# Score tiles between the halves of the row mask, and value products in four parts at three places

**Profile.** How to read it: one execution, slowest core, us unless ns; L and a number is a source line. 1 busy time by engine, 2 the same in 40 slices (tenths; PEclk the granted TensorE clock), 3 DMA queues, 4 the chain that set the end, 5 groups by cost and what they waited for, 6 DMA issues and landing times. The chain is left out here.

```text
span 1419.9 us, 27146 instructions
## 1 busy us (share of the span) xinstructions
PE 1302.7 (92%) x10821; PEld 798.2 (56%) x10823; DVE 894.0 (63%) x2232; ACT 719.5 (51%) x1572; POOL 173.7 (12%) x223
## 2 busy tenths in 40 slices
PE   5799898889999989998899899999889999998998
PEld 5445464556544555455544554556337777776776
DVE  4668476754578666776577747864654777775343
ACT  1468433222258655775478446854343666664121
POOL 1203110200003220322023201321000000000000
PEclk9999799999999999999999999999996999999999
DMA  3200000200000000000000000001103000000000
GB/s 121 80 11 3 1 1 1 89 22 0 1 23 3 2 21 1 24 2 1 21 24 3 1 22 24 3 1 48 62 0 122 1 1 1 1 1 1 1 1 15
DMA packets 5452, 26.98 MB, mean 19 GB/s; under 512 B 656, under 2 KB 3024, under 8 KB 4560
## 3 DMA queue, kind: packets, MB, share of 16 engines
q1 hardware_dynamic: 5328, 25.26, 4.9%
HBM read 24.73 MB, written 0.52 MB: 18 GB/s over the span
## 5 line engine op out<-in xcount | busy, mean ns | idle before, releaser
L1037 DVE TENSOR_REDUCE minus_max<-ps 128x2 f16<-128x1024 f32 (+2 forms) x320 | 252.5, 826 | 70.9 <-PE ps L1027 70.6
L1461 ACT ACTIVATE scratch<-ps 128x512 f32<-128x512 f32 (+1 forms) x480 | 232.1, 536 | 67.8 <-PE ps L1356 61.8
L1435 POOL TENSOR_SCALAR_AFFINE_SELECT scratch<-scratch 128x512 f32<-128x512 f32 x160 | 100.5, 640 | 561.1 <-ACT scratch L1461 561.1
L1356 PE MATMUL ps<-stacks 32*128 32x512 f16 (+3 forms) x640 | 143.3, 304 | 0.0
L1720 PEld LDWEIGHTS ps<-weights,hidden 128*128 128x128 f32 x1088 | 127.0, 192 | 16.7 <-issue 16.7
L1370 PE MATMUL ps<-scratch,stacks 128*32 128x256 f32 (+2 forms) x1600 | 127.9, 400 | 5.3 <-DVE hidden L1293 5.3
L1720 PE MATMUL ps<-weights,hidden 128*128 128x128 f32 x1088 | 127.1, 275 | 0.0
L1021 PE MATMUL ps<-stacks 32*128 32x128 f16 (+3 forms) x640 | 98.5, 305 | 5.0 <-DVE scratch L1182 4.1
L1356 PEld LDWEIGHTS ps<-stacks 32*128 32x128 f16 x640 | 45.0, 92 | 101.9 <-ACT scratch L1461 48.7
L1799 DVE TENSOR_TENSOR hidden<-hidden,ps 128x512 f32<-128x512 f32 x72 | 49.3, 687 | 79.4 <-ACT hidden L1766 79.1
L1027 PEld LDWEIGHTS ps<-row_masks 32*128 32x128 bf16 x2560 | 90.1, 93 | 16.0
(11 more groups left out here) (322 smaller groups left out, 2369.4 us busy)
## 6 DMA issues: line engine op xcount, KB each, us to landing
weights<-in_l3f SPq DMA_DIRECT2D x1, 4184.0 KB, 13.3
weights<-in_l1f SPq DMA_DIRECT2D x1, 3076.0 KB, 10.4
weights<-in_l2b SPq DMA_DIRECT2D x4, 768.5 KB, 4.2
weights<-in_l2a SPq DMA_DIRECT2D x4, 707.5 KB, 4.1
weights<-in_l0f SPq DMA_DIRECT2D x1, 2756.0 KB, 9.1
weights<-in_l3x SPq DMA_DIRECT2D x1, 2126.0 KB, 7.8
weights<-in_l0x SPq DMA_DIRECT2D x1, 2114.0 KB, 10.7
weights<-in_l2f SPq DMA_DIRECT2D x1, 1616.5 KB, 7.0
```

The costliest lines, as they stand in the source:

```text
L1037: return core.nc.vector.tensor_reduce(core.minus_max[:, u % 2, i, first:first + HROWS + 1:HROWS], banks[:, :, 0:(i + 1) * P], AX.X, ALU.ma ...
L1356: last = nc.tensor.matmul(ring_bank(place_of_tile(n))[:, col:col + w], core.k_stack[head_rows(j), c, b * S + kt * P:b * S + (kt + 1) * P], ...
L1435: nc.gpsimd.affine_select(diagonal, diagonal, pattern=[[0, HPC], [1, P]], compare_op=ALU.is_ge, fill=0.0, base=0, channel_multiplier=-1).t ...
L1461: nc.scalar.activation(core.head_probs[:, (u % 2) * HPC + k % HPC, at:at + w], ring_bank(place_of_tile(n))[:, 0:w], ACT.Exp, scale=float(H ...
```

**Starting point.**

| what | us |
|---|---|
| median of 3 runs (lowest, highest) | 1420.2 (1420.09, 1420.42) |
| the profiled execution's own time | 1421.64 |
| its span | 1419.9 |
| busy: TensorE | 1302.7 (92%) |
| busy: VectorE | 894.0 (63%) |
| busy: ScalarE | 719.5 (51%) |
| busy: GpSimd | 173.7 (12%) |
| granted TensorE clock, mean | 0.979 |

**Computes.**

```python
def sdpa(q, k, v, bias):
    scale = q.shape[-1] ** (-0.5)
    s = jnp.einsum('bhqd,bhkd->bhqk', q, k) * scale + bias
    p = jax.nn.softmax(s, axis=-1)
    return jnp.einsum('bhqk,bhkd->bhqd', p, v)
...
causal_bias = jnp.where(i[None, :] <= i[:, None], 0.0, NEG)[None, None]
...
q = apply_rope(split_heads(q, H), cos, sin)
k = apply_rope(split_heads(k, H), cos, sin)
o = merge_heads(sdpa(q, k, v, causal_bias)) @ Wo[l].T + bo[l]
```

**Change tried.** The pairs and tiles of the eight groups come in another order, and so do the heads of the twelve score tiles: a score tile now never uses the row group of a pair beside which it stands. A group's products are issued ahead of a score tile, its mask behind it. In the second group of a quarter a score tile stands between the two halves of the mask (in the third quarter it is the first group). The value parts are 512, 384, 128 and 256 columns long in place of 256, 256, 384, 128 and 256; the first stands at the end of the unit itself, the second in the first quarter of the next one, the last two together in its second quarter.

```diff
-TILE_ORDER = (0, 3, 2, 1)
-GROUP_PAIRS = (1, 0, 1, 1, 0, 1, 0, 0)
-GROUP_TILES = tuple(TILE_ORDER[GROUP_PAIRS[:g].count(GROUP_PAIRS[g])] for g in range(GROUPS))
+GROUP_PAIRS = (1, 0, 0, 1, 0, 1, 0, 1)
+GROUP_TILES = (0, 3, 0, 3, 1, 2, 2, 1)
+MASK_BLOCKS = tuple(range(P // HROWS))
...
+def row_mask(core, g, banks, blocks=MASK_BLOCKS):
+
+    nc = core.nc
+    pair, i = GROUP_PAIRS[g], GROUP_TILES[g]
+    for r in blocks:
         for k in range(2):
             j = 2 * pair + k
             last = nc.tensor.matmul(banks[:, k, i * P + HROWS * r:(i + 1) * P], core.row_masks[head_rows(j), 0, r, :],
                                     core.row_masks[head_rows(j), 1, r, HROWS * r:P], start=False,
-                                    stop=(r == P // HROWS - 1), tile_position=(HROWS * j, 0))
+                                    stop=(r == MASK_BLOCKS[-1]), tile_position=(HROWS * j, 0))
     return last
...
+    HEADS = (2, 0, 1, 3, 0, 1, 2, 3, 0, 1, 2, 3)
...
-    VALUE_PARTS = ((0, 0, S // 2), (0, S // 2, S), (1, P, S), (3, 3 * P, S), (2, 2 * P, S))
+    VALUE_PARTS = ((0, 0, S), (1, P, S), (3, 3 * P, S), (2, 2 * P, S))
+    PARTS_BEHIND = {(0, 0): (1,), (1, 0): (2, 3)}
...
             for u in range(UNITS + 1):
                 for quarter in range(QUARTERS):
                     groups, folded = early(u, quarter), u == UNITS - 1 and fold is not None
+                    two_first = bool(groups) and quarter == 2
                     if u < UNITS:
+                        if groups:
+                            rows(*groups[0])
                         scores(u, 3 * quarter)
-                        if groups:
-                            maxima(*groups[0])
+                        if two_first:
+                            mask(*groups[0], FIRST_HALF)
+                            scores(u, 3 * quarter + 1)
+                            mask(*groups[0], SECOND_HALF)
+                        elif groups:
+                            mask(*groups[0])
                         if quarter == 3 and u + 1 < UNITS:
                             turn_maxima(u + 1)
-                    if u >= 1 and quarter < 2:
-                        values(u - 1, 1 + 2 * quarter)
+                    if u >= 1:
+                        for part in PARTS_BEHIND.get((quarter, 0), ()):
+                            values(u - 1, part)
                     if u < UNITS:
-                        scores(u, 3 * quarter + 1)
+                        if groups:
+                            rows(*groups[1])
+                        if not two_first:
+                            scores(u, 3 * quarter + 1)
+                        if groups and not two_first:
+                            mask(*groups[1], FIRST_HALF)
...
-                    if u < UNITS:
-                        if len(groups) == 2:
-                            maxima(*groups[1])
...
                         scores(u, 3 * quarter + 2)
+                        if groups:
+                            mask(*groups[1], MASK_BLOCKS if two_first else SECOND_HALF)
...
-                    if u >= 1 and quarter < 2:
-                        values(u - 1, 2 + 2 * quarter)
...
                     if u < UNITS and quarter == 3:
                         values(u, 0)
```

More of the change, by code:

```diff
@@ L1002, with row_products @@
 GROUPS = 2 * NTB
-TILE_ORDER = (0, 3, 2, 1)
-GROUP_PAIRS = (1, 0, 1, 1, 0, 1, 0, 0)
-GROUP_TILES = tuple(TILE_ORDER[GROUP_PAIRS[:g].count(GROUP_PAIRS[g])] for g in range(GROUPS))
+GROUP_PAIRS = (1, 0, 0, 1, 0, 1, 0, 1)
+GROUP_TILES = (0, 3, 0, 3, 1, 2, 2, 1)
+MASK_BLOCKS = tuple(range(P // HROWS))
 def head_rows(j):
     return slice(HROWS * j, HROWS * (j + 1))
-def row_scores(core, u, g, banks):
+def row_products(core, u, g, banks):
     nc = core.nc
@@ L1023, in row_scores @@
                          tile_position=(HROWS * j, 0))
-    for r in range(P // HROWS):
+def row_mask(core, g, banks, blocks=MASK_BLOCKS):
+    nc = core.nc
+    pair, i = GROUP_PAIRS[g], GROUP_TILES[g]
+    for r in blocks:
         for k in range(2):
@@ L1028, in row_scores @@
                                     core.row_masks[head_rows(j), 1, r, HROWS * r:P], start=False,
-                                    stop=(r == P // HROWS - 1), tile_position=(HROWS * j, 0))
+                                    stop=(r == MASK_BLOCKS[-1]), tile_position=(HROWS * j, 0))
     return last
+def row_scores(core, u, g, banks):
+    row_products(core, u, g, banks)
+    return row_mask(core, g, banks)
 def row_maxima(core, u, g, banks):
@@ L1314, in emptied, with rows @@
                     pe.wait_ge(*exp_ready.at(before - min((before + 1) // (TILES + 1), UNITS - 1)))
-            def maxima(u, g):
+            def rows(u, g):
                 n = group(u, g)
@@ L1326, in maxima, with mask @@
                     pe.wait_ge(*max_ready.at(n - 1))
-                row_scores(core, u, g, row_banks(n)).then_inc(*rows_ready.up(1))
+                row_products(core, u, g, row_banks(n))
+            def mask(u, g, blocks=MASK_BLOCKS):
+                last = row_mask(core, g, row_banks(group(u, g)), blocks)
+                if blocks[-1] == MASK_BLOCKS[-1]:
+                    last.then_inc(*rows_ready.up(1))
+            def maxima(u, g):
+                rows(u, g)
+                mask(u, g)
             def join_maxima(u):
@@ L1345, in scores @@
             def scores(u, k):
-                b, c, j = u // NC, u % NC, k % HPC
+                b, c, j = u // NC, u % NC, HEADS[k]
                 n = u * TILES + k
@@ L1382, in _ @@
             spin(core, 4, ring_bank(1))
+            FIRST_HALF, SECOND_HALF = MASK_BLOCKS[:2], MASK_BLOCKS[2:]
             for u in range(UNITS + 1):
@@ L1412, in _ @@
                         scores(u, 3 * quarter + 2)
+                        if groups:
+                            mask(*groups[1], MASK_BLOCKS if two_first else SECOND_HALF)
                     if u >= 1 and quarter == 2 and u < UNITS:
                         turn_raw(pe, u - 1)
-                    if u >= 1 and quarter < 2:
-                        values(u - 1, 2 + 2 * quarter)
+                    if u >= 1:
+                        for part in PARTS_BEHIND.get((quarter, 1), ()):
+                            values(u - 1, part)
                     if u < UNITS and quarter == 3:
@@ L1460, in _ @@
                     act.wait_ge(*scores_ready.at(n + 1))
-                    nc.scalar.activation(core.head_probs[:, (u % 2) * HPC + k % HPC, at:at + w],
+                    nc.scalar.activation(core.head_probs[:, (u % 2) * HPC + HEADS[k], at:at + w],
                                          ring_bank(place_of_tile(n))[:, 0:w], ACT.Exp, scale=float(HD) ** -0.5).then_inc(*exp_ready.up(1))
```

**Outcome.** Change in run time: +3.3%.

The kernel with the change takes 1466.94 us (median of 4 runs, 1465.43 to 1468.12) against 1420.14 us before (4 runs): ratio 1.0329, 95% interval 1.0311 to 1.0347, 46.8 us slower. The profiled execution took 1466.58 us, its span is 1464.9 us, and the mean granted clock of TensorE fell from 0.979 to 0.956.

What follows compares the result with a forecast made beforehand. It took a ring between TensorE and VectorE to bound self-attention units: 8.1 us, 0.2 more, over 30 to 35 turns makes 6 to 7 us, less about 1 us in each stage's last unit; predicted 1426 us, 1408 to 1433.

Steps and rivals of the forecast that it cites:

- ring: Late self-attention units: TensorE and VectorE wait on each other through the row-maxima turn; 7.88 us a turn becomes 8.1.
- the 4.3 forecast: VectorE before the turn: five reductions in a row, the old four plus one of 768 elements, take 4.3 us.
- 3.75: TensorE from the turn to handing over the next unit's large group: falls from 4.45 to about 3.75 us.
- The sum: Self-attention stages: 0.2 us over 30 to 35 turns gives 6 to 7 us, less about 1; 1426 us predicted.
- about 1 us less in the last unit: Last unit of each stage: about 1 us is taken off the 6 to 7 us loss.
- That the kernel would become slower: Whole kernel: slower given chance 0.60, the same 0.16, faster 0.24.
- Two value places less: TensorE in each unit: two places fewer, each about 0.14 us of overhead, save some 0.3 us.
- pairs beside other heads' tiles: TensorE in each unit: pairs never sharing rows with the scores beside them save a little more.
- TensorE alone would fit in 7 us: Self-attention unit: TensorE's own work, now about 7.9 us, would fit in about 7 us.
- The strongest way to the other side: VectorE kept fed, pause before the large group closes: units about 7.5 us, kernel near 1406; faster overall given 0.24.

**Why the prediction was wrong.**

The main cause of the 46.8 us is TensorE's clock. In the first unit of each self-attention stage the change makes TensorE stand still for 0.64 us, since a group's products now stand ahead of the score tile and wait there for VectorE, which got the large group late. Behind this pause the granted clock fell to 0.50 for 10 to 14 us in all five stages of the recorded execution. At full clock a stage of the changed kernel takes 60.9 us from its first turn of the row maxima to its eighth (10.83 + 9.10 + 5 x 8.18, from a stage without a fall in a repeated execution); the five took 331.3, so 331.3 - 5 x 60.9 = 27 us of the 47.7 lost there are the clock's, 20 in the first two units and 7 in single later ones. With three idle products (products whose results nobody reads) in the pause and nothing else changed the kernel took 1444.9 us and the clock fell in no first unit; with the large group put first, which takes that pause away and adds no work, it did not either. So the pause is what the 20 us need. The 7 us in later units do not hang on it, as with the pause filled the clock fell in single later units all the same, which took 8.4 to 9.4 us; no run isolates their cause. The pause does not bring the fall each time: over three recorded executions of kernels that have it, 10 of 15 first units fell, and in a second set of runs the changed kernel took 1455.6 us. What decides between a fall and none after the same pause is open.

Point by point:

- *VectorE's last reductions, the turn behind them and TensorE's way from there to the next large group form a ring; it goes from 7.9 to 8.1 us, because five reductions run in a row in front of the turn.* Right: five in a row, 4.42 us against the 4.3 forecast, 3.70 for TensorE against 3.75, and 8.18 us a unit.
- *The sum: 0.2 us over 30 to 35 such turns, 6 to 7 us in all, so 1426 us.* This is the step that failed. It took all units to be like the late one whose rows were read, and the clock to stay where it was. The ring did cost 5 x 5 x 0.30 = 7.5 us. Not in the sum were the clock's falls, 27 us, and the first two units at full clock: (10.83 - 8.68) + (9.10 - 8.63) = 2.6 us a stage, 13 us in all. 7.5 + 27 + 13 = 47.5. The sum does not come out by its own terms either: with about 1 us less in the last unit of each of five stages it gives 1421 to 1422 us, and 1426 only with that term taken once. That the kernel would become slower was right, but the reason given for it made 7.5 of the 47.7 us.
- *Why the first unit is slower even at full clock*, which the prediction did not treat. In the repeated execution the first unit of a stage without a fall had two waits of TensorE for VectorE, 0.64 and 0.53 us, where the kernel before has none; that is 1.17 of the 2.15 us. The rest fits the idle products. First units hold one, of the whole array, ahead of each score tile. The change puts the group's products ahead of that idle product, so they no longer run beside the score tile. With the idle product moved in front of them, and the pause filled in both cases, the first unit went from 10.88 to 9.75 us, 0.32 of which is a shorter wait. The Trainium skill (TensorEngine Tiling (Array Packing), Key Properties) says that a change of tiling mode drains the engine. The trace is in line with that: in the changed kernel an idle product at 585.83 starts 0.20 us behind the row product at 585.63, whereas with the idle product moved, row products and a score tile start within 0.01 us (574.87 and 574.88).
- *Two value places less and pairs beside other heads' tiles take work off TensorE.* Not shown as a gain in the unit. With the value products alone put into the kernel before, a late unit went from 7.88 to 8.08 us, since 512 columns at the end of a unit lie in the ring. With the new order of groups, heads and masks and the value products left in five parts it was 7.62; with both it is 8.18. So the new order makes late units 0.26 us faster with five parts and 0.10 us slower with four, and the joined value parts cost more than the order gives. That TensorE alone would fit in 7 us was not shown.
- *About 1 us less in the last unit of each stage.* Right: where the clock did not fall, it takes 15.02 us against 15.79 from the last turn of a stage to the start of its last value product, and 93.06 against 93.95 from the last turn to the first of the next stage. It is the value parts' doing: put alone into the kernel before they give 15.02 too.
- *The strongest way to the other side, units of 7.5 us and 1406 us.* Units of 7.62 came when the value products were put back into five parts, but the kernel still took 1438.6 us, for its first units took 10.83 to 13.1.

**What to carry to other kernels.**

Add up a pipelined stage by its units, the first ones apart: a change that costs 0.3 us a unit in the steady state opened a pause of 0.64 us where the pipeline fills, and behind it the clock stood at half for 7 to 14 us. Idle products that are there for the clock belong to the order of the work: whoever moves products across them has to look at where they then stand. Where two engines hand work to each other in a ring, work out the ring for every point at which one of them could run dry, as the longest one counts; the forecasts that took only one of them missed: units of 7.2 to 7.5 us for the large group first, which took 8.04, and 0.14 us less for the value parts alone, which took 0.2 more.

**What the runs showed of the hardware.**

In the first unit of a stage a pause of 0.64 us, between stretches in which TensorE was busy by its records, was followed in 10 of 15 cases by a fall of the granted clock from 1.00 to 0.50 that lasted 7 to 14 us. It began 0.9 to 2.5 us behind the pause in nine of them and 4.6 us in one. The same program with the same pause kept 1.00 in other stages of the same execution: 60.85 us for seven intervals without the fall, 65.99 with it. The length of the pause alone does not make the fall: in the changed kernel TensorE also stood still for 0.64 us behind the second stage, waiting for ScalarE (at 494.59), and the clock stayed at 1.00; and a wait of 0.53 us in the first unit was followed by no fall with the pause filled or the large group first. With five value parts and the pause the runs took 1425.1 to 1445.5 us at mean clocks of 0.976 to 0.960; with the large group first 1435.1 to 1438.7 at 0.980 to 0.978.
